# Moving the diagonal additions to VectorE, splitting the third layer's end by graph, and reordering four engines in a graph-network kernel

## What was changed

1. The additions of (1+eps) to the diagonal blocks (`add_self`, 8 instructions) are issued by DVE instead of POOL.
2. The end of the third layer (`turn_x3`, `high_x3`, `low_x3`, `copy_x3t`, `conv1`, `hidden_conv`) is done per graph, each graph in a bank of its own (transposes in banks 0 and 1, the 1x1 convolution in banks 2 and 3). Its waits count graphs instead of pairs. `space` now waits for the convolution's activation, which reads bank 3.
3. The lists of calls of PE, ACT, DVE and POOL are in a new order. The parameters of the batch norms (`conv_parameters`) are made before the first layer's roots on POOL, and `zero_edges` later.

POOL:

```diff
-            def add_self(p, g):
-
-                if p.k == 0:
-                    pool.wait_ge(sem("self_diag"), 1)
-                pool.wait_ge(sem(f"x_adjt_in{g}_{p.k}"), 16)
-                for t in range(tiles):
-                    op = pool.tensor_tensor(p.adj_diag[:, tiles * g + t, :], p.adjt(g)[:, t, t * P:(t + 1) * P], self_diag[:, :],
-                                            ALU.add)
-                op.then_inc(sem("adj_diag"), 1)
...
             ones(a)
             bias_rows()
             layer_parameters()
-            add_self(a, 0)
-            zero_edges(a)
-            add_self(a, 1)
+            conv_parameters()
             rsqrt(0, a, 0)
             rsqrt(0, a, 1)
-            zero_edges(b)
-            add_self(b, 0)
+            rsqrt(0, b, 0)
             ones(b)
-            rsqrt(0, b, 0)
-            add_self(b, 1)
             rsqrt(0, b, 1)
             rsqrt(1, a, 0)
             rsqrt(1, a, 1)
@@ -419,24 +404,25 @@
             sum_taps(4, 8)
             rsqrt(1, b, 0)
             rsqrt(1, b, 1)
-            conv_parameters()
             low_weights(0)
             low_weights(1)
             low_weights(2)
             low_weights(3)
+            low_weights(4)
             rsqrt(2, a, 0)
+            zero_edges(a)
             rsqrt(2, a, 1)
-            low_weights(4)
             low_weights(5)
             low_weights(6)
             low_weights(7)
             rsqrt(2, b, 0)
             low_weights(8)
             low_weights(9)
+            low_weights(10)
+            rsqrt(2, b, 1)
             multiply_factors(a, "right")
-            rsqrt(2, b, 1)
             multiply_factors(a, "left")
-            low_weights(10)
+            zero_edges(b)
             multiply_factors(b, "right")
             low_weights(11)
             low_weights(12)
```

ACT, the functions of point 2 and the part of the list around the end of the third layer:

```diff
-            def high_x3(p):
-                act.wait_ge(sem("x3t_ps"), p.n)
-                act.activation(p.x3h[:, :], p.bank[:, 0, :], ACT.Copy).then_inc(sem("x3_high"), 1)
-
-            def copy_x3t(p):
-
-                act.wait_ge(sem("x3_parts"), p.n)
-                act.activation(p.x3t, p.bank[:, 0, :], ACT.Copy).then_inc(sem("x3t"), 1)
-
-            def hidden_conv(p):
-
-                act.wait_ge(sem("conv1"), p.n)
-                if p.k == 0:
+            def high_x3(p, g):
+                act.wait_ge(sem("x3t_ps"), 2 * p.k + g + 1)
+                act.activation(p.x3h[:, graph(g)], p.bank[:, g, 0:nodes], ACT.Copy).then_inc(sem("x3_high"), 1)
+
+            def copy_x3t(p, g):
+
+                act.wait_ge(sem("x3_parts"), 2 * p.k + g + 1)
+                act.activation(p.x3t[:, graph(g)], p.bank[:, g, 0:nodes], ACT.Copy).then_inc(sem("x3t"), 1)
+
+            def hidden_conv(p, g):
+
+                act.wait_ge(sem("conv1"), 2 * p.k + g + 1)
+                if p.k == 0 and g == 0:
                     act.wait_ge(sem("vectors"), 1)
                 act.wait_ge(sem("zero_edges"), p.n)
                 inner = slice(pad // 2, pad // 2 + half)
-                act.activation(p.hc[:, :, inner, :], by_parity(p.bank[:, 2, :]),
+                act.activation(p.hc[:, g, inner, :], p.bank[:, 2 + g, 0:nodes].rearrange("p (n r) -> p n r", r=2),
```

```diff
             high_weights(2)
+            high_weights(3)
             copy_q(a, 1)
             norm1(b)
-            high_weights(3)
             negate_max(a, 0)
             copy_x2t(b, 0)
             exponentials(a, 0)
             exponentials(a, 1)
+            copy_x2t(b, 1)
             copy_q(b, 0)
-            copy_x2t(b, 1)
             negate_max(a, 1)
+            copy_expo_t(a, 0)
             exponentials(a, 2)
             exponentials(a, 3)
-            copy_expo_t(a, 0)
+            high_weights(4)
+            high_weights(5)
+            negate_max(b, 0)
             copy_expo_t(a, 1)
-            negate_max(b, 0)
+            high_weights(6)
             exponentials(b, 0)
             copy_q(b, 1)
+            high_weights(7)
             exponentials(b, 1)
-            high_weights(4)
+            norm2(a)
             copy_expo_t(b, 0)
-            high_weights(5)
-            high_weights(6)
-            norm2(a)
+            high_x3(a, 0)
             negate_max(b, 1)
             exponentials(b, 2)
             exponentials(b, 3)
-            high_x3(a)
+            high_x3(a, 1)
             copy_expo_t(b, 1)
-            high_weights(7)
-            copy_x3t(a)
-            hidden_conv(a)
+            hidden_conv(a, 0)
+            hidden_conv(a, 1)
+            copy_x3t(a, 0)
+            copy_x3t(a, 1)
             high_weights(8)
+            norm2(b)
             features(a, "right0")
             high_weights(9)
+            high_weights(10)
             features(a, "right1")
+            relu_msg(a)
+            high_x3(b, 0)
+            copy_x3t(b, 0)
             features(a, "left0")
-            high_weights(10)
-            norm2(b)
+            features(a, "left1")
...
```

DVE, the addition, the low part, the start and the end of the list:

```diff
+            def add_self(p, g):
+
+                if p.k == 0:
+                    dve.wait_ge(sem("self_diag"), 1)
+                dve.wait_ge(sem(f"x_adjt_in{g}_{p.k}"), 16)
+                for t in range(tiles):
+                    op = dve.tensor_tensor(p.adj_diag[:, tiles * g + t, :], p.adjt(g)[:, t, t * P:(t + 1) * P], self_diag[:, :],
+                                            ALU.add)
+                op.then_inc(sem("adj_diag"), 1)
...
 
-            def low_x3(p):
-                low("x3_parts", p.x3l[:, :], p.bank[:, 0, :], p.x3h[:, :], p, "x3_high")
+            def low_x3(p, g):
+                dve.wait_ge(sem("x3_high"), 2 * p.k + g + 1)
+                dve.tensor_tensor(p.x3l[:, graph(g)], p.bank[:, g, 0:nodes], p.x3h[:, graph(g)].bitcast(F32), ALU.subtract)\
+                    .then_inc(sem("x3_parts"), 1)
...
             bias_in_parts()
+            add_self(a, 0)
             prelu_parameter()
             scaled_part(a, 0)
             residual0(a, 0)
             statistics0(a, 0)
+            add_self(a, 1)
             scaled_part(a, 1)
             residual0(a, 1)
             statistics0(a, 1)
-            norm0(a)
+            add_self(b, 0)
             scaled_part(b, 0)
             residual0(b, 0)
+            norm0(a)
             statistics0(b, 0)
             scaled_part(b, 1)
             residual0(b, 1)
-            negative_mask(a)
+            mask_adjacency(a)
             statistics0(b, 1)
+            add_self(b, 1)
             residual1(a, 0)
             statistics1(a, 0)
             norm0(b)
             residual1(a, 1)
+            negative_mask(a)
...
@@ -1084,22 +1094,22 @@
             old_share(b, 0, 2)
             before_new(b, 0, 2)
             norm3(a, 2, 4)
+            new_share(b, 0, 2)
             old_share(b, 2, 3)
             reset_state(b, 2, 3)
-            new_share(b, 0, 2)
+            mix(b, 0, 2)
             before_new(b, 2, 3)
+            statistics3(b, 0, 2)
+            new_share(b, 2, 3)
             reset_state(b, 3, 4)
-            mix(b, 0, 2)
+            old_share(b, 3, 4)
             before_new(b, 3, 4)
-            new_share(b, 2, 3)
-            statistics3(b, 0, 2)
+            norm3(b, 0, 2)
             new_share(b, 3, 4)
-            old_share(b, 3, 4)
             mix(b, 2, 3)
             mix(b, 3, 4)
             statistics3(b, 2, 3)
             statistics3(b, 3, 4)
-            norm3(b, 0, 2)
             norm3(b, 2, 3)
             norm3(b, 3, 4)
```

PE:

```diff
-            def turn_x3(p):
-                for k in range(blocks):
-                    pe.wait_ge(sem(f"x3_g{k // tiles}"), tiles * p.k + k % tiles + 1)
-                    op = pe.transpose(block_of(p.bank[:, 0, :], k), p.x3[:, k, :], ident[:, :])
+            def turn_x3(p, g):
+                for t in range(tiles):
+                    pe.wait_ge(sem(f"x3_g{g}"), tiles * p.k + t + 1)
+                    op = pe.transpose(block_of(p.bank[:, g, :], t), p.x3[:, tiles * g + t, :], ident[:, :])
                 op.then_inc(sem("x3t_ps"), 1)
 
-            def conv1(p):
-                pe.wait_ge(sem("x3_high"), p.n)
-                if p.k == 0:
+            def conv1(p, g):
+                pe.wait_ge(sem("x3_high"), 2 * p.k + g + 1)
+                if p.k == 0 and g == 0:
                     pe.wait_ge(sem("w_parts"), split_until(0))
-                split(p.bank[:, 2, :], C1, p.x3h[:, :], p.x3l[:, :], True, True, p, "x3_parts").then_inc(sem("conv1"), 1)
+                split(p.bank[:, 2 + g, 0:nodes], C1, p.x3h[:, graph(g)], p.x3l[:, graph(g)], "x3_parts", 2 * p.k + g + 1)\
+                    .then_inc(sem("conv1"), 1)
 
             def space(p):
-                split(p.bank[:, 3, :], SE, p.x3h[:, :], p.x3l[:, :], True, True, p, "x3_parts").then_inc(sem("s_ps"), 1)
+
+                pe.wait_ge(sem("hc"), 2 * p.n)
+                split(p.bank[:, 3, :], SE, p.x3h[:, :], p.x3l[:, :], "x3_parts", 2 * p.n).then_inc(sem("s_ps"), 1)
 
             def messages(p):
```

(152 more changed lines are left out.)

47 lines of the change are left out of this document (22 added, 25 removed).

## The computation

```python
x = _layernorm(x + _L0_gnn_ref(x, adj, W, bias, prelu_a))      # out = adj @ (x @ W) + bias, then PReLU
x = _layernorm(x + _L1_gnn_ref(x, adj, eps, W1, b1, W2, b2))   # h = (1 + eps) * x + adj @ x; relu(h @ W1 + b1) @ W2 + b2
x = _layernorm(x + _L2_gnn_ref(x, nodemask, adj, W))           # softmax(mask((x @ W @ x.T) * adj)) @ x
x = _layernorm(x + _L3_gnn_ref(x, adj, ...))
# L3: h = relu(bn1(conv1x1(x))); h = bn2(conv17(h)); x_conv = relu(h + x)
#     s = x @ w_se.T + b_se; A = exp(-|s_n - s_m|^2) * adj; x_nmp = A @ relu(x @ w_msg.T + b_msg)
#     GRU cell: gates from [x_conv, x_nmp] @ w_ih.T + b_ih and x @ w_hh.T + b_hh; (1 - z) * n + z * x
```

## Baseline

| | |
|---|---|
| measured time, median of 3 | 93.47 us (93.4 to 94.27) |
| profiled execution: time / span of its slowest core | 93.58 / 91.8 us |
| spans of the 8 cores | 91.0 to 91.8 us |
| busy PE / DVE / ACT / POOL | 79.6 (87%) / 63.9 (70%) / 53.2 (58%) / 51.8 us (56%) |
| chain that ended last, by engine | PE 59%, DVE 12%, POOL 9%, DMA 7%, ACT 4% |

### Profiler output for the unedited kernel

How to read it: one execution, slowest core, us unless ns; L and a number is a source line. 1 busy time by engine, 2 the same in 40 slices (tenths; PEclk the granted TensorE clock), 3 DMA queues, 4 the chain that set the end, 5 groups by cost and what they waited for, 6 DMA issues and landing times.

```text
span 91.8 us, 1564 instructions; the slowest of 8 cores (91.0 to 91.8 us)
## 1 busy us (share of the span) xinstructions
PE 79.6 (87%) x517; PEld 72.3 (79%) x517; DVE 63.9 (70%) x200; ACT 53.2 (58%) x125; POOL 51.8 (56%) x93
## 2 busy tenths in 40 slices
PE   3996998999997999979999999999999999995000
PEld 3984887898994789748999999999999998994000
DVE  0825458979487868686997997035916978898990
ACT  4111573746877998998965789967026418634100
POOL 6996639788987898899998601980000020020350
PEclk9999999999999999999999999999999999999955
DMA  2789999982000000000000000000000001001003
GB/s 36 191 224 318 296 273 331 341 281 94 6 0 4 4 0 0 7 0 0 0 0 0 0 7 0 0 0 0 0 0 0 7 0 57 0 4 57 0 0 114
DMA packets 2460, 6.08 MB, mean 66 GB/s; under 512 B 274, under 2 KB 1042, under 8 KB 2324
## 3 DMA queue, kind: packets, MB, share of 16 engines
q1 hardware_dynamic: 2448, 5.98, 20.9%
q10 hardware_dynamic: 4, 0.01, 0.1%
HBM read 5.46 MB, written 0.52 MB: 65 GB/s over the span
## 4 chain that ended last, share of the span: by engine, by line
PE 59%; DVE 12%; POOL 9%; DMA 7%; ACT 4%; issue 4%; POOLq 1%; SPq 1%; DVEq 0%
PE bank L1301 20%; PE bank L1341 14%; DMA x_adjt<-in_x_adj_t 7%; POOL rstd L371 5%; PE bank L1129 4%; DVE bn L772 2%; PE bank L1249 2%; PE bank L1277 2%; PE bank L1190 2%; POOL var_eps L365 1%; PE bank L1258 1%; DVE room L783 1%; PE bank L1120 1%; PE bank L1123 1%; PE bank L1114 1%
## 5 line engine op out<-in xcount | busy, mean ns | idle before, releaser
L382 POOL TENSOR_TENSOR rstd<-var_eps,minus_half 128x2 f32<-128x2 f32 (+1 forms) x5 | 3.3, 668 | 24.2 <-DVE var_eps L976 24.1
L1301 PE MATMUL bank<-conv_h,w_hi 128*128 128x256 f32 x52 | 15.1, 291 | 0.0
L1301 PE MATMUL bank<-conv_l,w_hi 128*128 128x256 f32 x52 | 14.7, 283 | 0.0
L1301 PE MATMUL bank<-conv_h,w_lo 128*128 128x256 f32 x52 | 14.7, 283 | 0.0
L357 POOL TENSOR_TENSOR w_lo<-w_raw,w_hi 128x384 fp32r<-128x384 f32 (+1 forms) x13 | 13.1, 1033 | 0.0
L1301 PEld LDWEIGHTS bank<-conv_h,w_hi 128*128 128x128 f32 x52 | 9.9, 190 | 0.0
L1301 PEld LDWEIGHTS bank<-conv_h,w_lo 128*128 128x128 f32 x52 | 9.8, 189 | 0.1
L1301 PEld LDWEIGHTS bank<-conv_l,w_hi 128*128 128x128 f32 x52 | 9.8, 189 | 0.0
L371 POOL TENSOR_TENSOR rstd<-var_eps,minus_half 128x2 f32<-128x2 f32 x12 | 9.3, 776 | 0.5
L398 POOL TENSOR_TENSOR room<-room 96x512 f32<-96x512 f32 x4 | 5.6, 1403 | 5.2 <-ACT room L544 5.2
L594 ACT ACTIVATE room<-bank 128x512 f32<-128x512 f32 (+1 forms) x5 | 2.6, 512 | 6.9 <-PE bank L1341 6.9
(11 more groups left out here) (150 smaller groups left out, 248.8 us busy)
## 6 DMA issues: line engine op xcount, KB each, us to landing
x_adjt<-in_x_adj_t SPq DMA_DIRECT2D x4, 384.0 KB, 7.0
w_raw<-in_w_split SPq DMA_DIRECT2D x1, 1280.0 KB, 14.0
adj<-in_adj SPq DMA_DIRECT2D x2, 512.0 KB, 12.8
w_raw<-in_w_split SPq DMA_DIRECT2D x1, 576.0 KB, 15.7
mask<-in_mask SPq DMA_DIRECT2D x2, 256.0 KB, 12.0
out_x<-room SPq DMA_DIRECT2D x3, 128.0 KB, 1.7
w_all<-in_w_full SPq DMA_DIRECT2D x1, 320.0 KB, 8.2
out_x<-room SPq DMA_DIRECT2D x2, 64.0 KB, 1.8
```

The costliest lines, as they stand in the source:

```text
L1301: op = pe.matmul(out.rearrange("p (g n) -> p g n", g=2), block_of(wp, w), part[which][:, :, k:k + half], start=(at == 0 and n == 0 and gro ...
```

## Forecast, written ahead of the run

The prediction took TensorE to bound the kernel. Its terms summed as 93.47 - 1.2 (waits won) + 0.3 (new last-layer waits) + 0.3 (tail), about 92.9 us, with a range of 92.0 to 94.0 us.

## Timing with the edit

New time over old: 0.9894, so faster.

The changed kernel took 93.02 us (median; 92.42 to 94.51), the kernel before 93.66 us in the same comparison. The ratio of the two is 0.9894, with a 95% interval of 0.9853 to 0.9935: about 1.0 us, or 1.1%, faster.

A forecast was written before the change was run, and what follows sets the result against it.

The forecast's parts named there:

- 1.2 us of them as won: TensorE's waits on L1180, L1211, L1258 and L1120 in the first three layers: 1.2 of 1.7 us counted as won.
- its largest chance, 0.53: Whole kernel: 0.53 for within 1%, against 0.32 for faster and 0.15 for slower by over 1%.
- Its start: Start of TensorE's nearly always busy stretch: first real product put at about 8 us, end of last at about 84 us.
- The credit to the diagonal additions: First two layers: without the additions and with early convolution parameters, GpSimd answers sooner, shortening waits on L1180 and L1211.
- The 0.3 us allowed for new waits in the last layer: Last layer: the new order puts norms of factors and messages close to their users; 0.3 us allowed as lost.
- the wait of 1 us or more: Last layer's distances and gates: TensorE waits for pair a's work behind b's activations on ScalarE; about 94.3 us; slower 0.15.
- The tail: Behind the last product, 7.9 us: VectorE does b's first two tiles' norm ahead of the last tile's share; 0.3 us lost.
- 0.6 lost: Two losses of 0.3 us each: new waits in the last layer, and VectorE's order behind the last product.

## Review

### Why the prediction was right, and where it was not

**What was right.** It said that the change takes nothing from TensorE's products, that TensorE's waits in the first three layers are what can be won, and it counted 1.2 us of them as won. It expected 92.9 us with a range of 92.0 to 94.0. The kernel took 93.02 us, 0.9894 of the time before (0.9853 to 0.9935). TensorE's listed waits from the first layer's second graph on went from 2.03 to 1.05 us, in the median of the cores. In the gain it was further off than in the time: 0.6 us expected and 1.0 us measured (0.6 to 1.4). It gave its largest chance, 0.53, to a change within 1%, and the interval of the measured one lies on both sides of 1%. Its start was misread too: the first product on real data starts at 4.70 us, and what starts at about 8 us is that of the second graph.

**The main cause of the outcome** is the third layer: from the first transpose of x2 to the last layer's messages TensorE took 19.62 us before and 18.70 us after. 0.60 of the 0.92 us come from the per-graph end of that layer together with the new order. With that end done for a whole pair at a time again in the changed kernel, all else new, that stage took 19.30 us and the last layer another 0.27 us more, and the gain of the whole kernel fell from 1.1% to 0.4% (ratio 0.9956). With the per-graph end put alone into the kernel before, in three forms, the stage took 20.22 us and the kernel was 0.4 to 1.4% slower. In the new order the first graph's transposes fill a wait of 0.69 us; in the old order its norm comes too late for that, and the bank that the second graph now occupies makes a new wait. With ScalarE's and TensorE's new lists of the third layer added to the per-graph end the stage came only to 19.62 us. Which of the remaining lists leads from there to 18.70 us stays open. The other 0.32 us of this stage's gain are there with the end done for a whole pair too; they go with TensorE's wait for pair b's norm of the second layer, 0.51 us before and 0.17 after.

**The credit to the diagonal additions was wrong.** The prediction said that GpSimd, without them and with the convolution's parameters made early, answers the statistics sooner and so shortens the waits of the first two layers. These waits did shrink, from 0.70 to 0.35 us ahead of the second layer and from 0.51 to 0.17 us behind it, and for the second the traces show GpSimd's answer 0.34 us sooner. But with the additions back on GpSimd and all else changed, both waits stayed short in the median (0.38 and 0.17 us), and the four stages added up to 82.21 us instead of 82.14. Only where a core's loads landed early did the additions hold GpSimd up, by 0.5 and 0.8 us, and such a core is not the slowest. Whether the early parameters do it was not run alone, and the cause of GpSimd's pause of 0.48 us in the kernel before is open.

**The first layer was missed.** From the second graph's first product to the transposes of x2 the new lists take 15.90 us instead of 15.49, a loss that the prediction did not have. It is not in the size of the waits, 0.7 us in both: one wait of 0.70 us became two of 0.36 and 0.35 us, the first of them new. Three warm-up products of 0.59 us moved into this stretch and the product that spreads the gate bias moved out. With the warm-up products back in front it took 15.76 us; with the whole old front put back it took 16.42 us, because the rest of the order asks for pair b's first graph sooner. How the other 0.27 us divide was not run.

**The 0.3 us allowed for new waits in the last layer** did not come, nor did the wait of 1 us or more by which the prediction saw a slower kernel: TensorE shows no wait there, and that stage went from 40.33 to 40.00 us. 0.27 of the 0.33 us left with the per-graph end when it was taken out of the changed kernel, while put alone into the kernel before it left that stage at 40.34 to 40.41 us.

**The tail had the wrong sign.** The prediction counted the norm of pair b's first two tiles, put ahead of the last tile's share on VectorE, as 0.3 us lost. The stretch behind the last product fell from 7.89 to 7.57 us. The last norm ends 5.6 us behind the last product in both kernels, so the norm put ahead cost nothing there. But its store no longer queues behind that of the first two tiles: two stores are issued at the end instead of three, and the last issue ends 0.35 us behind the last norm instead of 0.66. With ScalarE's and VectorE's old tail lists both put back the stretch was 7.87 us; with VectorE's alone 8.47 us.

The terms that missed offset each other: 0.92 + 0.33 + 0.32 us won, less 0.41 us lost, against 1.2 won and 0.6 lost in the prediction. That the number was near is in part luck, for a sum in which one sign, one cause and one stage were off.

### What to carry to other kernels

Before crediting an instruction that leaves a busy engine, ask what waits for that engine at that place; 8 additions left GpSimd here, and with them put back the stages grew by 0.07 us. Splitting a step into halves pays only if the first half's input is ready early enough to fill a wait; measure it inside the order that it was made for, and alone, as the two can differ in sign (0.90 us won, 0.65 us lost). At the end of a kernel look at the stores too: one issued early leaves fewer in the queue behind the last result.

### What was not expected of the hardware

- When the first products can start decides which core is the slowest. In the profiled run of the changed kernel, the time from the second graph's first product to the end of the span is 82.1 to 82.3 us on all eight cores, while that product starts between 7.14 and 8.89 us. Nearly all of the spread of the spans, 89.2 to 91.0 us, lies ahead of it. On four of the cores, the slowest among them, TensorE waits 0.58 to 0.91 us for a load there; on the other four no wait is listed just ahead of it.
- Two in-order lists can clash by more than either is worth. VectorE's old tail list with ScalarE's new one made the tail 8.47 us, where the old ones together gave 7.87 us and the new ones 7.57 us.
- The longest wait on TensorE need not be on the path. Two forms of the per-graph end in the kernel before differed in TensorE's wait at the transposes of the third layer (0.80 us in one, 0.39 us at a later one in the other), and their stage was 20.22 us in both. In both, TensorE waited once more behind them, 0.16 us, for the activated convolution, and that wait took up what the shorter one had left.
